# A graph network kernel: both edge orders sorted by node, and layer 0's attention without its score gather pass

**Trace summary.** How to read it: one execution, slowest core, us unless ns; L and a number is a source line. 1 busy time by engine, 2 the same in 40 slices (tenths; PEclk the granted TensorE clock), 3 DMA queues, 4 the chain that set the end, 5 groups by cost and what they waited for, 6 DMA issues and landing times.

```text
span 7906.2 us, 104115 instructions
## 1 busy us (share of the span) xinstructions
PE 4648.5 (59%) x26022; PEld 3219.5 (41%) x26022; DVE 5396.4 (68%) x12669; ACT 938.1 (12%) x1655; POOL 4985.0 (63%) x4886
## 2 busy tenths in 40 slices
PE   0365454556765775676477456774567557753654
PEld 0355233444443443343344344443444344432333
DVE  7866984337884445444544688888888798887666
ACT  0011000002221001000100102221122202220001
POOL 2878406777776777677777715774277607755771
PEclk9865995557776566665666677886788677876777
DMA  1000001003335335334533642336233623335662
GB/s 44 2 2 2 6 3 20 2 2 95 105 102 152 105 105 124 117 105 104 138 105 105 142 133 75 105 105 147 73 105 105 127 91 104 105 83 151 204 202 63
DMA packets 408119, 723.88 MB, mean 92 GB/s; under 512 B 108974, under 2 KB 259959, under 8 KB 408055
## 3 DMA queue, kind: packets, MB, share of 16 engines
q0 software_dynamic: 217760, 522.02, 26.3%
q1 hardware_dynamic: 190295, 201.12, 8.2%
HBM read 632.57 MB, written 89.75 MB: 91 GB/s over the span
## 4 chain that ended last, share of the span: by engine, by line
POOL 39%; issue 23%; DVE 17%; DMA 10%; PE 7%; DVEq 2%; ACT 1%; POOLq 0%; ACTq 0%; SPq 0%
POOL G L517 35%; POOL early L533 4%; DMA G<-node_table,rows 3%; DMA early<-relation_table,rec_dst 3%; DMA relation_rows<-early 2%; DVE G L1540 2%; DVE HY L1161 1%; DVE HY L1163 1%; PE ps L589 1%; PE ps L787 1%; PE ps L790 1%; DVE HY L1160 1%; DVE acc L1401 1%; DMA G<-node_table_scaled,rows 1%; PE ps L731 1%
## 5 line engine op out<-in xcount | busy, mean ns | idle before, releaser
L517 POOL DMA_INDIRECT G<-node_table,rows x3080 | 2911.4, 945 | 1605.6 <-issue 892.8
L1401 DVE TENSOR_TENSOR acc<-acc,ps 128x256 f32 (+2 forms) x3520 | 1489.9, 423 | 1130.1 <-PE ps L787 964.6
L790 PE MATMUL ps<-HY,OHA 128*128 128x264 f32 (+1 forms) x4400 | 1647.6, 520 | 914.0 <-DVE HY L1386 571.0
L790 PEld LDWEIGHTS ps<-HY,OHA 128*128 128x128 f32 x4400 | 1004.8, 249 | 1363.2 <-DVE HY L1386 764.9
L787 PE MATMUL ps<-G,OHA 128*128 128x256 f32 x2640 | 1212.8, 608 | 569.3 <-DMA G<-node_table,rows 535.7
L787 PEld LDWEIGHTS ps<-G,OHA 128*128 128x128 f32 x2640 | 704.2, 294 | 1077.0 <-DVE acc L1401 629.6
L1386 DVE TENSOR_TENSOR HY<-G,ps 128x512 f32<-128x512 f32 x880 | 602.8, 685 | 271.4 <-DMA G<-node_table,rows 251.0
L517 POOL DMA_INDIRECT G<-score_table,rows x440 | 437.6, 994 | 444.6 <-ACT rows L907 321.7
L496 POOL DMA_INDIRECT records_src<-stage,idx x425 | 613.2, 1443 | 143.8 <-issue 121.9
L533 POOL DMA_INDIRECT early<-relation_table,rec_dst x440 | 566.0, 1286 | 199.0 <-issue 109.9
L517 POOL DMA_INDIRECT G<-node_table_scaled,rows x440 | 435.9, 991 | 244.8 <-issue 129.5
(11 more groups left out here) (393 smaller groups left out, 6321.2 us busy)
## 6 DMA issues: line engine op xcount, KB each, us to landing
relation_rows<-early SPq DMA_DIRECT2D x440, 128.5 KB, 3.6
HY<-relation_rows SPq DMA_DIRECT2D x55, 1028.0 KB, 6.2
G<-node_table,rows POOLq DMA_INDIRECT x3080, 2.7
OHA<-source_low_rows SPq DMA_DIRECT2D x165, 256.0 KB, 3.2
node_table<-HY SPq DMA_DIRECT2D x7, 3200.0 KB, 14.7
G<-score_table,rows POOLq DMA_INDIRECT x440, 2.5
early<-relation_table,rec_dst POOLq DMA_INDIRECT x440, 4.3
G<-node_table_scaled,rows POOLq DMA_INDIRECT x440, 3.0
```

The costliest lines, as they stand in the source:

```text
L517: pool.indirect_dma_start(out=d_(k), out_offset=None, in_=t_, in_offset=bass.IndirectOffsetOnAxis(ap=rows[:, k, c_:c_ + 1], axis=0)).then_ ...
L790: last = nc.tensor.matmul(ps[:, bank, 0:w], OH[:, s, :], M[:, s, 0:w], start=True, stop=True)
L1401: ins = v.tensor_tensor(part, part, ps[:, k % BANKS[kind], 0:w], ALU.add)
```

**Timings so far.**

- Time, median of 3 runs: 7911.75 us (7910.89 to 7914.02)
- The profiled execution: 7908.0 us, its span 7906.2 us
- Mean granted TensorE clock: 0.709 of full speed
- TensorE busy: 4648.5 us (59%)
- VectorE busy: 5396.4 us (68%)
- GpSimd busy: 4985.0 us (63%)
- ScalarE busy: 938.1 us (12%)
- Gathers of node rows, 3080: 2911.4 us of GpSimd, 945 ns each
- Gathers of scores, 440: 437.6 us of GpSimd, 994 ns each
- Gathers of relation rows, 440: 566.0 us of GpSimd, 1286 ns each

**Computes.**

```python
h = features @ W_layer.T + b_layer
a1 = (h @ w_a1.T + b_a1)[:, 0]
a2 = (h @ w_a2.T + b_a2)[:, 0]
row = indices[0]   # src
col = indices[1]   # dst
v = leaky_relu(a1[row] + a2[col], negative_slope=0.01)
m = segment_max(v, row, num_segments=n)
ev = exp(v - m[row])
s = segment_sum(ev, row, num_segments=n)
att = ev / s[row]
out = segment_sum(att[:, None] * h[col], row, num_segments=n)
```

**Change tried.** The `src` order is now ranked fully by node as well: `rank` runs twice, and the block sort is gone. In a turn of `rank` the keys of the 17 columns come as rows from HBM, spread to all partitions by a DMA, and one VectorE instruction per column compares them, masks them and adds up the rank; before, TensorE spread the keys into PSUM by three matmuls per column. For the `src` order each turn also writes its 17 columns of record addresses, and GpSimd waits for one turn's addresses at a time. The node features, in whose place the key rows lie, are loaded after the rankings. `edge_keys`, `spread` and `run_maxima` serve both orders, with one head for layer 0; pass 0 and its score table go. The sums are zeroed after the spread. The relation gathers are dealt out otherwise: 65, 40, 40 and 75 in the gaps before four passes, and 70, 70 and 80 beside the spreads of the three later attention layers, their stores issued by ScalarE.

```diff
-PASSES = [("max", "src", 1, SLOPE0), ("attend", "src", 1, SLOPE0),
+PASSES = [("attend", "src", 1, SLOPE0),
           ("plain", "dst", 1, 0), ("plain", "dst", 1, 0), ("plain", "dst", 1, 0),
...
-REL_AT = {1: 0, 2: 84, 3: 144, 4: 204, 5: 316, 6: 378, 7: T}
+REL_GAP = {1: (0, 65), 2: (65, 105), 3: (105, 145), 4: (145, 220)}
+REL_SPREAD = {1: (220, 290), 2: (290, 360), 3: (360, T)}
...
+            def key_load(n, o, t, g, first=False):
+
+                if not first:
+                    sp.wait_ge(s_rused, SC_TURNS + 1 if isinstance(t, int) and t == 0 else t + n * SC_TURNS)
+                sp.dma_start(key_row[g].rearrange("p c n -> p (c n)"), key_rows[o].rearrange("c e -> (c e)")
+                             [bass.ds(t * (SC_U * EP), SC_U * EP)].partition_broadcast(EP)).then_inc(s_key[g], 16)
...
-                    for q, at in enumerate(RK_AT):
-
-                        pe.wait_ge(s_rused, t * 5 + (q + 5 if q < 1 else q + 3 if q < 2 else q + 4))
-                        for k in range(at, min(at + RK, SC_U)):
-                            to = ps[0:EP, 6 + q % 2, (k - at) * EP:(k - at + 1) * EP]
-                            nc.tensor.matmul(to, R_low[g][:, k:k + 1].to_broadcast([EP, EP]), ident_b[0:EP, 0:EP], start=True, stop=False)
-                            nc.tensor.matmul(to, R_low[g][:, SC_U + k:SC_U + k + 1].to_broadcast([EP, EP]), ident_b[0:EP, 0:EP],
-                                             start=False, stop=False)
-                            last = nc.tensor.matmul(to, ident_b[0:EP, 0:EP], R_tri, start=False, stop=True)
-                        last.then_inc(s_rrow, 1)
...
-                    for q, at in enumerate(RK_AT):
-                        w = min(RK, SC_U - at)
-                        dve.wait_ge(s_rrow, t * 5 + (q + 1))
-                        eq = R_eq[q % 2][:, 0:w * EP].rearrange("p (k n) -> p k n", k=w)
-                        v.tensor_tensor(eq, ps[0:EP, 6 + q % 2, 0:w * EP].rearrange("p (k n) -> p k n", k=w),
-                                        R_key[:, bass.ds(t * SC_U + at, w)].unsqueeze(2).to_broadcast([EP, w, EP]),
-                                        ALU.is_equal).then_inc(s_rused, 1)
-                        dve.wait_ge(s_rused, t * 5 + (q + 6))
-                        ins = v.tensor_reduce(R_rank[:, bass.ds(t * SC_U + at, w)], eq, AX.X, ALU.add)
...
+                    dve.wait_ge(s_rhot, t + (past + 1))
+                    dve.wait_ge(s_key[g], t * 8 + (16 + n * 16 * USES_OF[g]) - 8 * g)
+                    for k in range(SC_U):
+                        ins = v.scalar_tensor_tensor(R_same[:, k, :], key_row[g][:, k, :], R_ks[g][:, k:k + 1], R_tri,
+                                                     ALU.is_equal, ALU.mult, accum_out=R_rank[g][:, k:k + 1])
+                    ins.then_inc(s_rused, 1)
...
-            sort(0, "src")
-            degrees(0, "src")
-            rank("dst")
+            keys()
+            rank(0, "src")
+            rank(1, "dst")
             place()
-            def attention():
-                L(v.tensor_scalar(ESN3[:, :, 0:1], ESN3[:, :, 0:1], sc[:, 1:2], None, ALU.add))
-                dve.sem_inc(s_tab_sc, 1)
...
-                edge_keys()
-                tile_pass(0)
-                maxima(SLOPE0)
-                split_targets()
-                dve.wait_ge(s_lowst, 16)
-                tile_pass(1)
...
+            def attention(l, n_att, dst_vec):
+
+                heads = H if l else 1
...
                 spread(l)
                 run_maxima(l)
+                if not l:
+                    dve.sem_inc(s_acc, 1)
                 tile_pass(n_att)
...
+                    if heads == 1:
+                        ins = v.tensor_tensor(part[:, 0:U * B].rearrange("p (z m) -> p z m", z=2), ps[:, at:at + 2, 0:4 * B],
+                                              OHK[:, RING[k], :].rearrange("p (z m) -> p z m", z=2), ALU.mult)
...
+                    for t in range(*REL_SPREAD.get(l, (0, 0))):
+                        q = t % RS
+                        act.wait_ge(rel_got[q], 16 * (t // RS + 1))
+                        act.dma_start(rel_rows[t, :, :], RST[:, q, :]).then_inc(rel_put[q], 16)
```

More of the change, by code:

```diff
@@ L37 @@
 RING = (0, 1, 2, 0, 1)
-RK = 4
+KEY_CHUNKS = ((0, 106), (106, 106), (212, 106), (318, 107))
 VC = 5
 V_TURNS = EC // VC
-RK_AT = tuple(range(0, 17, RK))
 NB = 5
@@ L47 @@
 assert SC_TURNS * SC_U == EC and SC_TURNS % 2 == 1
-BANKS = {"max": 8, "plain": 4, "relate": 4, "attend": 4}
+BANKS = 4
 PRIME = U
@@ L182, in gnn_program @@
         FG = sb("FG", [P, 2 * B * H])
[L185 to L188, removed]
+        scan_reset = {("dst", d): sb(f"scan_reset_{d}", [CH, 4 * P], BF16) for d in ("ahead", "back")}
+        run_out = {("dst", d): sb(f"run_out_{d}", [P, T], BF16) for d in ("ahead", "back")}
+        row_cut = {("dst", d): sb(f"row_cut_{d}", [P, T], BF16) for d in ("ahead", "back")}
+        carry_cut = {("dst", d): sb(f"carry_cut_{d}", [P, T], BF16) for d in ("ahead", "back")}
+        peer_block = {"dst": sb("peer_block", [P, T], BF16)}
         seg_end = sb("seg_end", [P, T + U], BF16)
-        src_block = sb("src_block", [P, T], BF16)
         lane = sb("lane", [P, 1])
@@ L218, in gnn_program @@
         A = acc[:, :]
-        S_scan = HY[0:EP, 0:B * EC]
         S_src, S_dst, S_typ, S_i = (A[0:EP, n * EC:(n + 1) * EC].bitcast(I32) for n in range(4))
-        S_q, S_f, S_pos, S_zero = (A[0:EP, (4 + n) * EC:(5 + n) * EC] for n in range(4))
-        S_recf = HY[0:EP, B * EC:(B + 4) * EC]
+        S_q, S_f, S_pos, S_adr = (A[0:EP, (4 + n) * EC:(5 + n) * EC] for n in range(4))
+        S_adr = S_adr.bitcast(I32)
+        S_recf = X[0:EP, 10 * EC:14 * EC]
         S_rec = S_recf.bitcast(I32)
-        S_adr = HY[0:EP, (B + 4) * EC:(B + 5) * EC].bitcast(I32)
         S_local = A[0:EP, 8 * EC:9 * EC]
-        assert 13 * EC <= B * W and (B + 5) * EC <= 2 * B * D
+        key_row = [X[0:EP, n * SC_U * EP:(n + 1) * SC_U * EP].rearrange("p (c n) -> p c n", n=EP) for n in range(2)]
+        assert 13 * EC <= B * W and 14 * EC <= (B - 1) * D and 2 * SC_U * EP <= 10 * EC
+        at = 1100
+        for d in ("ahead", "back"):
+            scan_reset["src", d] = A[0:CH, at:at + 2 * P].bitcast(BF16)
+            at += 2 * P
+        for masks in (run_out, row_cut, carry_cut):
+            for d in ("ahead", "back"):
+                masks["src", d] = A[:, at:at + T // 2].bitcast(BF16)
+                at += T // 2
+        peer_block["src"] = A[:, at:at + T // 2].bitcast(BF16)
+        at += T // 2
+        assert at <= 13 * EC and T % 2 == 0
         HOT = G[0:EP, :, :].rearrange("p u d -> p (u d)").bitcast(BF16)
@@ L247, in gnn_program @@
         CAR = [G_flat[:, n * 4 * T:(n + 1) * 4 * T].rearrange("p (h t) -> p h t", h=H) for n in range(2)]
[L250 to L253, removed]
+        R_key, R_prod = (HY[0:EP, n * EC:(n + 1) * EC] for n in range(2))
+        R_at = 2 * EC
         R_cnt = [HY[:, R_at + n * 450:R_at + (n + 1) * 450] for n in range(2)]
@@ L257, in gnn_program @@
         R_open = HY[:, R_at + 6 * 450:R_at + 7 * 450]
[L258 to L263, removed]
+        R_turn = [HY[:, R_at + 3200 + n * 1088:R_at + 3200 + (n + 1) * 1088].bitcast(BF16).rearrange("p (c n) -> p c n", n=P) for n in range(2)]
+        R_tri = HY[0:EP, R_at + 5400:R_at + 5400 + EP]
+        R_same = HY[0:EP, R_at + 7900:R_at + 9000].bitcast(BF16)[:, 0:SC_U * EP].rearrange("p (c n) -> p c n", n=EP)
+        R_ks = [HY[0:EP, R_at + 5600 + n * 20:R_at + 5600 + n * 20 + SC_U] for n in range(2)]
+        R_rank = [HY[0:EP, R_at + 5640 + n * 20:R_at + 5640 + n * 20 + SC_U] for n in range(2)]
+        R_look = HY[0:EP, R_at + 5680:R_at + 5680 + SC_U]
+        R_a, R_b = (HY[0:EP, R_at + 5700 + n * 20:R_at + 5700 + n * 20 + SC_U] for n in range(2))
+        R_i, R_j = (HY[0:EP, R_at + 5740 + n * 20:R_at + 5740 + n * 20 + SC_U].bitcast(I32) for n in range(2))
+        R_keys = {"src": HY[0:EP, R_at + 5800:R_at + 5800 + EC], "dst": HY[0:EP, R_at + 6300:R_at + 6300 + EC]}
+        R_rows = {o: HY[0:107, R_at + 6800 + n * 4 * EP:R_at + 6800 + (n + 1) * 4 * EP] for n, o in enumerate(("src", "dst"))}
+        assert R_at + 9000 <= 2 * B * D
         V4 = A[0:EP, 9 * EC:13 * EC].rearrange("p (f c) -> p f c", f=4)
@@ L316, in gnn_program @@
         s_ohc = sem("bf16_rows_ready")
-        s_rhot, s_rturn, s_rcopy, s_rpre, s_rlook, s_rtaken, s_rrow, s_rused = (sem(n) for n in (
+        s_rhot, s_rturn, s_rcopy, s_rpre, s_rlook, s_rtaken, s_rused = (sem(n) for n in (
             "rank_rows_ready", "rank_turned", "rank_copied", "rank_sums_ready", "rank_looked_up", "rank_taken",
-            "rank_keys_spread", "rank_keys_used"))
+            "rank_keys_used"))
+        s_keyf, s_key_ps, s_keyr, s_keyst = (sem(n) for n in ("keys_ready", "keys_turned", "key_rows_ready", "key_rows_stored"))
+        s_key = [sem(f"key_rows_loaded{k}") for k in range(2)]
         s_kt, s_kps, s_kend, s_kend_ps, s_low, s_lowst = (sem(n) for n in (
@@ L403, in _ @@
```

(186 more changed lines are left out.)

384 lines of the change are left out of this document (153 added, 231 removed).

**Predicted.** The prediction took layer 0's score gather pass to be bound by GpSimd's gathers, 414 of 545 us busy. Its terms, 545 - 146 + 28 + 96 = 523 us saved, gave 7390 us, range 7290 to 7500.

**Outcome.** Run time went down by 6.4%.

The kernel after takes 7407.92 us (median of 4 runs, 7405.41 to 7409.92) against 7911.32 us before (4 runs): a ratio of 0.9363, 95% interval 0.9347 to 0.9379. The predicted time was 7390 us with a range of 7290 to 7500 us. The profiled execution after has a span of 7403.4 us, 502.8 us less than before.

What follows compares the result with a forecast made beforehand.

Steps and rivals of the forecast that it cites:

- The score pass goes and brings 545 us: Layer 0's score gather pass: all of it lies on the path to the attend pass, so removal gives 545 us.
- spread, maxima, zeroing and a second set of edge keys add 146 us: Replacement of layer 0's score pass: spread 88 us, run maxima 16, zeroing 7, second edge keys 35; 146 us added.
- The 35 us: Ahead of layer 0's spread: a second set of edge keys was to add 35 us.
- The new sorting saves 28 us: Sorting: block sort of some 150 us goes, second ranking comes; two rankings take 600 us against 628, 28 us saved.
- The turn of 12 us: Ranking: one turn without the matmuls that spread the keys was put at 12 us, against 19 us in the old ranking.
- VectorE waits in each turn for the matmuls that spread the keys; without them a turn is short: Old ranking: 478 us for 25 turns, VectorE busy only 307 us, because it waits for the key-spreading matmuls.
- In the conv gaps, 40 instead of 60 relation gathers save 31 us each, in the first gap 34 us: Gaps ahead of conv passes: fewer relation gathers and stores save 31 us twice, and about 34 us in the first gap.
- The estimate of 83 us for the computing: Conv gaps with 40 relation gathers: layer norm and product set the gap, an estimated 83 us.
- The gaps before the attention layers give 0: Gaps before attention layers: they give little, and gathers beside the spreads cost some of that; together 0.
- Key rows of 1 MB a turn might take 25 us to load beside the scatters: Ranking, the slower case: 50 turns of 25 us take 1250 us, time 8040 us; chance of slower 0.03.

**Why the prediction was right, and where a term of it was not.**

The time is 7407.92 us where 7390 us was predicted. The main cause is the score gather pass of layer 0: it lay whole on the path, and a one-head spread with run maxima does its work in 100 us. From the end of `place` to the first gather of layer 0's attend pass the timeline shows 649.0 us before and 211.8 us after; two kernels that differ by this alone differed by 443 us. The rest is 94 us won by the new dealing of the relation gathers, less 34 us lost by the sorting. That the total came within 18 us is partly luck: the sorting came out 64 us worse than forecast, and the removal of the score pass 38 us better.

- *The score pass goes and brings 545 us; spread, maxima, zeroing and a second set of edge keys add 146 us.* Right in mechanism. The 545 us were read from a window that left out both ends of the pass: from the end of layer 0's scores to the first gather of its attend pass the kernel before took 585 us, 571.5 us of it from the first score gather to the last. What came in its place took 148 us: the spread 86.5 us and the maxima 13.7 us, against 88 and 16, the edge keys 36.2 us, against 35, and the rest zeroing and starting. The 35 us stood for one more set of edge keys, and that reason was wrong: a set takes 18 us. But the one set of the kernel before ran beside its score gathers (it ended at 1231.6 us, the gathers began at 1219.1 us) and cost little, and now two sets stand on the path ahead of layer 0's products.
- *The new sorting saves 28 us.* This step failed, in its sign: the new sorting alone, put into the kernel before, cost 34 us. The turn of 12 us was nearly right (12.8 and 11.8 us). Wrong was the price of what goes: the block sort was read as 150 of the first 160 us, but it ran from 15.6 to 132.2 us, 117 us; the wait for the records' fill ahead of it and the table of tile blocks behind it (27.5 us) stay. And the old ranking's 478 us was set against a new one of 300 us, where it took 472 us, the two new ones 615 us, and 9 us of key rows and set-up were left out: 615 + 9 - 472 - 117 = +35 us.
- *VectorE waits in each turn for the matmuls that spread the keys; without them a turn is short.* The size was right: with the old turn in both rankings the kernel took 345 us more than the kernel after, and VectorE waited 5.4 us a turn. The reason was half right: 3.7 of the 5.4 us were the look-up matmuls that stand ahead of the key matmuls on TensorE, and the key rows win by letting VectorE compare keys meanwhile. Without the short turn the second ranking would have eaten most of what the score pass gave.
- *In the conv gaps, 40 instead of 60 relation gathers save 31 us each, in the first gap 34 us.* The mechanism held: the gaps passed from the gathers to layer norm and product, and putting the old dealing back cost 94 us. The sizes were too large: 20, 20 and 23 us. The estimate of 83 us for the computing was right (2646.3 to 2730.3 us, 84 us), but it starts some 10 us after the pass's last gather was issued, when its last tiles have landed and been summed, and the relation gathers used those 10 us already.
- *The gaps before the attention layers give 0.* Here 10, 6 and 15 us were won. In the kernel before, the loads that a spread starts with came behind the last relation stores: ahead of the first of these spreads the last relation gather landed at 4595 us, and the load took from 4596 to 4602 us. In the kernel after no relation gather is left in the chain ahead of a spread. The gathers beside the spreads cost nothing that ends later: they finished at 4226, 5074 and 5944 us, ahead of the last one-hots of the three spreads at 4276, 5129 and 5979 us, and from the first one-hot to the last a spread took 149.1 to 149.6 us, against 148.5 to 148.6 us. The 31 us won here made up for the shortfall in the conv gaps, so that the sum of the six, 96 us, met the 94.6 us measured by two errors that cancelled.
- *Key rows of 1 MB a turn might take 25 us to load beside the scatters.* They did not hold a turn up: in the `src` ranking the DMA engines are busy 0.28 of the time at 79 GB/s, and no wait of VectorE ends on such a load.

**What to carry to other kernels.**

A pass whose cost is the issue of one gather per tile cost as much here for rows of 16 bytes (571.5 us) as for rows of 1 KB (550 us); if the wanted values can be spread by one-hot matmuls from SBUF, the whole pass goes, and the order that this needs may cost time by itself and still pay. Before a stage is written off as saved, read its own first and last instruction instead of a window around it: of the 150 us booked for the sort here, 33 belonged to neighbours that stayed. A wait is put down to the instruction that ended it; what that engine did earlier in the same wait has to be read too. When background transfers are taken out of a gap, the gain ends where the gap's own computing ends, so it pays to size each share by that length and to put the rest beside stages that leave the queue's engine idle.

**What the runs showed of the hardware.**

VectorE held up indirect DMAs on the ranking stretch. VectorE's one-hot comparison of two SBUF inputs started at 155.3 and at 167.7 us and took 2.42 us each time; GpSimd's scatters, from its timeline of the kernel after:

```profile
154.70 1.18 POOL L534 DMA_INDIRECT records_src<-stage,idx  x1 [0.30 <-issue]
156.19 2.65 POOL L534 DMA_INDIRECT records_src<-stage,idx  x1 [0.30 <-issue]
159.13 1.22 POOL L534 DMA_INDIRECT records_src<-stage,idx  x1 [0.30 <-issue]
...
166.69 1.18 POOL L534 DMA_INDIRECT records_src<-stage,idx  x1 [0.30 <-issue]
168.18 3.02 POOL L534 DMA_INDIRECT records_src<-stage,idx  x1 [0.30 <-issue]
171.50 1.23 POOL L534 DMA_INDIRECT records_src<-stage,idx  x1 [0.31 <-issue]
```

The two scatters that were issued during a comparison took 2.65 and 3.02 us and ended some 1.1 us after it, about a scatter's usual length; the others took 1.2 us, and the comparisons kept their 2.42 us. The Trainium skill, page "SBUF — State Buffer", section "Who interferes with whom", says that a VectorE instruction with two SBUF inputs contends with a GpSimd instruction that reads SBUF, and calls such contention an exclusive lock; the trace agrees with that. It cost nothing here, since the scatters end at 896 us and the sorted edges are needed only after `place`, at 1183 us.

The price of an indirect DMA hardly depended on the row: 945 ns for 128 rows of 1 KB and 994 ns for 128 rows of 16 bytes, with 300 ns of issue between them in both.
